# Second batch norm split between GpSimd and the last vector add, all normalised chunks on ScalarE, pair loop unrolled

## Chip, cores and metric

One core of one Trainium2 chip. The metric is device time in microseconds (us) of one execution of the whole program; lower is better. Engines are called by their names in the profile: PE is TensorE, PEld its weight loads, DVE the vector engine, ACT the scalar engine, POOL GpSimd, SP the sync engine, which issues the plain DMAs.

## What is computed

The input x holds 16 images of 512 channels and 64x64 pixels, float32. Two residual layers follow one another:

```
x = x + L0(gn(x))   # per pixel: similarity to 512 dictionary rows, best row; keep the pixel or take the row
x = x + L1(gn(x))   # sign, 3x3 depthwise conv, batch norm 1, sign, 1x1 conv, batch norm 2
batchnorm(y) = y * inv + (b - m * inv),  inv = g * rsqrt(v + eps)   # one pair of numbers per channel
```

`gn` is a group norm over 16 channels of an image. The part that is changed is batch norm 2 and the addition of its result to x: `x + pw * inv + bias`, where `pw` is the result of the 1x1 convolution, and the place where one copy of the normalised x of layer 0 is made.

## The kernel before

An image lies in SBUF as `X[128, 2, 4, 4096]`: two halves (one image each, used in turn) and four channel chunks k. A program period p runs 32 steps, and in it layer 0 of image p (the `match` part) goes beside layer 1 of image q = p-1 (the `before` part), while the statistics of image p+1 are gathered (`more`). Period 0 has no layer 1, period 16 (`NI`) no layer 0. Steps 0 to 31 make eight blocks b of four steps t each; block b is 8 rows (512 pixels) of the image. Every engine has its own list of instructions, written out in this order by hand, and the engines meet through counting semaphores only, so an instruction that waits holds all that stands behind it on its engine.

Layer 0, for block b+1 while block b is matched: each step takes one channel chunk. `norm_chunk` writes the normalised chunk in float32 to `g_ring` (two deep): on ACT (L439) in blocks 0, 1, 6 and 7 (`NORMED_BY_ACT`), on DVE (L682) in blocks 2 to 5. `high` (ACT, L446) writes it again as float16, `low` (POOL, L366) subtracts the two, `square` (ACT, L455) and `add_squares` (POOL, L359) build the norm of the pixels. The squares of a block are made at its steps 1, 2 and 3, two of them at step 3 (`SQUARES`). PE multiplies three times (L903 to L905), DVE takes the best match (`top` L697, `where` L702, then four tiny instructions in `choose`, L710 to L716, at the last step of a block), and POOL fetches the chosen rows by four indirect DMAs (`gather`, L375). They are transposed back by PE (L930), merged and added by DVE (`keep` L724, `residual` L732) from three steps later on.

Layer 1 runs in 16 units i = 4u + k, u being a quarter and k the channel chunk, at steps 8 (units 0, 1), 9 (units 2, 3), 10 (unit 4) and so on to 21 (unit 15): `signs` on ACT (L480, L482) a step ahead, `pack` on DVE (L745 to L749), nine depthwise matmuls (`depthwise`, L946), `round_lower` on DVE (L763) with `carry` (L755), a matmul that takes the lower half off (`take_lower_off`, L953), and two `mids` on ACT (L494). Each step from 10 to 25 then has two products (`pointwise`, L962), each four matmuls into one of two PSUM banks `pwp`. Product (u, m) covers output chunk n = m % 4 of the block u (m < 4) or u + 4 (m >= 4). One step later come `second_norm` on ACT (L503, in place in PSUM) and `finish` on DVE (L772, `X += pwp`); both stand first in their engine's step. PE may overwrite a bank only when the finish two products before is done (`out_ok`). `products_of(s)` gives the products of step s: (0,0) and (0,1) at step 10, (0,2) and (0,3) at 11, (1,2) and (1,3) at 15, (2,2) and (2,3) at 19, (3,2) and (3,3) at 23.

POOL's list in a block (b < 7) is: low for k = 0, 1, 2, first add of squares, low for k = 3, two more adds of squares, gather. Periods 1 to 14 are seven passes of a loop (`Fori`) over two periods each on every engine; counts to wait for are computed in registers there. `wait_apart` puts a wait on a semaphore that is always set (`begun`) ahead of the others.

Of the kernel before, what the change touches and what calls it, by code (L numbers as in the profile page):

```python
# [44 lines left out]
NB = 8  # L45
# [30 lines left out]
SQUARES = {1: (0,), 2: (1,), 3: (2, 3)}  # L76
NORMED_BY_ACT = (0, 1, NB - 2, NB - 1)
SCALE_AT = 29
# [15 lines left out]
def at_least(engine, sem, value):  # L94

    if isinstance(value, int) and value <= 0:
        return
    engine.wait_ge(sem, value)


def wait_apart(engine, begun, *waits):

    waits = [(sem, value if isinstance(value, int) else engine.to_reg(value)) for sem, value in waits]
    engine.wait_ge(begun, 1)
    for sem, value in waits:
        at_least(engine, sem, value)


def conv_net(nc, x, dic, w_dw, w_pwT, bn, out):
# [5 lines left out]
    with ctx:  # L117
# [91 lines left out]
        const_in = sem("const_in")  # L209
        begun = sem("begun")  # L210
        table_in = sem("table_in")
# [42 lines left out]
        pw_ok = sem("pw_ok")  # L254
        y_ok = sem("y_ok")
        out_ok = sem("out_ok")
# [22 lines left out]
        def _(sp):  # L279
# [38 lines left out]
            with sp.Fori(0, NI // 2 - 1) as pair:  # L318
                p = pair * 2 + 1
                period(p, 1, True)  # L320
                period(p + 1, 0, True)
# [8 lines left out]
        def _(pool):  # L330
            pool.memset(g_ring[:, 0, :], 0.0).then_inc(zero_ok, 1)
            pool.sem_inc(begun, 1)
            pool.memset(ident[:], 0.0).then_inc(id_ok, 1)
# [28 lines left out]
            def low(p, b, k):  # L362
# [4 lines left out]
                                   ALU.subtract).then_inc(lo_ok, 1)  # L367

            def gather(p, b):

                s = b % 2
                wait_apart(pool, begun, (pick, cnt(p, b, 4, 4)),
                                        (back_ok, cnt(p, b - 1, KC)))
# [29 lines left out]
            for k in range(1, KC):  # L403
                add_squares(0, 0, k)
            period(0, True)
            with pool.Fori(0, NI // 2 - 1) as pair:
                p = pair * 2 + 1
                period(p, True)
                period(p + 1, True)
            period(NI - 1, False)  # L410


        @block.scalar
        def _(act):
# [56 lines left out]
            def signs(q, half, i):  # L471

                u, k = i // KC, i % KC
                r0, r1 = rows_of(u)
                wait_apart(act, begun,
                           (mean_step, 2 * q + 2 if i == 0 else 0),
                           (pack_ok, q * CS + i - 1 if i >= 2 else 0))
# [10 lines left out]
            def mids(q, i, h):  # L488

                u, k = i // KC, i % KC  # L490
                wait_apart(act, begun,
                           (lower_ok if h else upper_ok, q * CS + i + 1),
                           (pw_ok, q * 2 * CS + 2 * KC * (u - 1) if u >= 2 else 0))
# [5 lines left out]
            def second_norm(q, u, m):  # L499

                n = m % KC
                act.wait_ge(pw_ok, q * 2 * CS + (2 * KC * u + m + 1))
                a.activation(pwp[m % 2][:], pwp[m % 2][:], ACT.Identity, bias=bn_b[:, 1, n:n + 1],  # L503
                             scale=bn_i[:, 1, n:n + 1]).then_inc(y_ok, 1)

# [57 lines left out]
            period(0, 0, False, True, True)  # L563
            with act.Fori(0, NI // 2 - 1) as pair:
# [8 lines left out]
        def _(dve):  # L573
# [53 lines left out]
            def chunk_stats(p, half, b, k):  # L627

                wait_apart(dve, begun, (loaded[b][k * PARTS[b] // KC], 16 * (p + 1)))
                v.bn_stats(bn6[:, k, b, :], X[:, half, k, px(b)]).then_inc(stat_bn, 1)  # L630

            def group_means(p):


                n = p * STAT_STEPS
                wait_apart(dve, begun, (stat_bn, NB * KC * (p + 1)))
# [40 lines left out]

            def norm_chunk(p, half, b, k):


                at_least(dve, lo_ok, cnt(p, b, KC, max(k - 1, 0)))
                v.tensor_scalar(g_ring[:, k % 2], X[:, half, k, px(b)], gm[:, k:k + 1],  # L682
                                aff_g[:, 0, k:k + 1], ALU.subtract, ALU.mult).then_inc(g_ok, 1)

            def take_norm(p, b):
# [8 lines left out]
            def top(p, b, t):  # L694

                wait_apart(dve, begun, (sim_ok, cnt(p, b, NT, t + 1)))
                v.max(tops[:, b % 2, t], sim[t % 2][:]).then_inc(top_ok, 1)  # L697

            def where(p, b, t):

                wait_apart(dve, begun, (top_ok, cnt(p, b, NT, t + 1)))
                v.max_index(top_at[:, b % 2, t], tops[:, b % 2, t], sim[t % 2][:]).then_inc(top_used, 1)  # L702
# [16 lines left out]
            def keep(p, half, b, k):  # L719

                wait_apart(dve, begun, (kept_ok, cnt(p, b, 1, 1)),
                                       (gsel_ok, cnt(p, b, KC, k + 1)),
# [12 lines left out]
            def pack(q, i):  # L735
# [3 lines left out]
                up, low = halves[:, i % 2, 0, 0:r1 - r0], halves[:, i % 2, 1, 0:r1 - r0]  # L739
                wait_apart(dve, begun,  # L740
                           (sign_ok, q * CS + i + 1),
                           (carried, q * (CS - KC) + (i - KC + 1) if u else 0),
# [104 lines left out]
            period(0, 0, False, True, True)  # L847
            with dve.Fori(0, NI // 2 - 1) as pair:
                p = pair * 2 + 1
# [7 lines left out]
        def _(pe):  # L857
# [81 lines left out]
            def depthwise(q, i):  # L939
                k = i % KC  # L940
                wait_apart(pe, begun,
                           (pack_ok, q * CS + i + 1),
                           (mid_ok, 2 * (q * CS + i - 1) if i >= 2 else 0))
# [12 lines left out]
            def pointwise(q, u, m):  # L956

                n = m % KC
                wait_apart(pe, begun, (mid_ok, 2 * (q * CS + KC * (u + 1)) if m == 0 else 0),
                                      (out_ok, q * 2 * CS + (2 * KC * u + m + 1)))  # L960
# [40 lines left out]
            pe.wait_ge(dve_setup, 5)  # L1001
            with pe.Fori(0, NI // 2 - 1) as pair:
                p = pair * 2 + 1
# [30 lines left out]
```

## Time and profile before

| what | value |
|---|---|
| median of 3 runs | 3224.39 us |
| lowest, highest run | 3218.11, 3225.27 us |
| span of the profiled execution, first to last instruction | 3218.5 us |
| busy DVE, PE, ACT, POOL | 2856.3, 2766.3, 2437.7, 1612.4 us |
| mean granted clock of PE, share of full | 0.964 |
| DMA | 409.64 MB, mean 127 GB/s |

The profiled execution is one of its own: 3218.5 us is its span; the time around the span is not in the profile, and the runs lie between 0.4 us below that span and 6.8 us above it. Busy time is the time in which an engine had an instruction under way; matmul ends are modelled, and neighbouring instructions overlap a little. A time in the trace counts from the start of the span.

### The profile page before, as it was taken

How to read it: one execution, taken by the hardware profiler on the slowest of the kernel's cores; microseconds unless marked ns; L12 is line 12 of the kernel's file. 1: busy time of each engine (PE TensorE's matmuls, PEld its weight loads, DVE VectorE, ACT ScalarE, POOL GpSimd, SP SyncE). 2: the span in 40 equal slices, each digit the busy share in tenths (PEclk: the TensorE clock that was granted, in tenths of full speed). 3: DMA queues.
4: the chain of work that ended last, by engine and by line, in shares of the span. 5: the costliest groups of instructions: out<-in, count | busy, mean ns of one | idle time of the engine just before them, and what ended most of it. 6: DMA issues, size and time to landing. Idle time of an engine off the chain costs nothing.

```text
span 3218.5 us, 53006 instructions
## 1 busy us (share of the span) xinstructions
PE 2766.3 (86%) x14338; PEld 1359.2 (42%) x14448; DVE 2856.3 (89%) x6379; ACT 2437.7 (76%) x3554; POOL 1612.4 (50%) x1422
## 2 busy tenths in 40 slices
PE   3779899798988989889798897989989798897978
PEld 1334444344444444444344443444444344443443
DVE  6989989898998989989898898989989799898975
ACT  4559688686877868778696786868878687886968
POOL 3754454545545454464645546455454554645440
PEclk9999999999999999999999999999999899999989
DMA  6214425244252543515344252442515335253232
GB/s 249 65 53 133 158 93 190 71 139 150 92 192 59 171 126 112 178 49 186 112 139 153 77 190 86 136 153 92 197 53 174 120 115 183 59 184 99 92 105 105
DMA packets 180248, 409.64 MB, mean 127 GB/s; under 512 B 15041, under 2 KB 15041, under 8 KB 179906
## 3 DMA queue, kind: packets, MB, share of 16 engines
q1 hardware_dynamic: 138962, 271.64, 24.8%
q0 software_dynamic: 40960, 134.25, 13.9%
q8 instruction: 132, 2.16, 0.3%
q14 instruction: 194, 1.59, 0.2%
HBM read 271.62 MB, written 135.27 MB: 126 GB/s over the span
## 4 chain that ended last, share of the span: by engine, by line
PE 39%; DVE 25%; issue 14%; DMA 10%; ACT 7%; POOL 3%; DVEq 1%; SPq 1%; ACTq 0%; another core or an unknown queue 0%; POOLq 0%
PE dwp L946 9%; DMA out<-X 8%; PE pwp L962 7%; PE sim L903 5%; PE sim L904 5%; PE sim L905 5%; PE back L930 5%; DVE bn L630 4%; DVE X L732 3%; DVE X L772 3%; DVE top_at L702 3%; ACT halves L482 2%; DMA X<-in_x 2%; DVE tops L697 2%; ACT g_hi L446 1%
## 5 line engine op out<-in xcount | busy, mean ns | idle before, releaser
L366 POOL TENSOR_TENSOR g_lo<-g_ring,g_hi 128x512 f16<-128x512 f32 x512 | 596.9, 1171 | 1040.8 <-DVE g_ring L682 664.7
L903 PE MATMUL sim<-dT_hi,g_hi 128*128 128x512 f16 x2048 | 799.1, 390 | 67.8 <-POOL g_lo L366 56.6
L904 PE MATMUL sim<-dT_lo,g_hi 128*128 128x512 f16 x2048 | 799.5, 390 | 0.0
L905 PE MATMUL sim<-dT_hi,g_lo 128*128 128x512 f16 x2048 | 797.5, 389 | 0.0
L375 POOL DMA_INDIRECT rows<-table,row_at x512 | 497.0, 971 | 295.3 <-issue 265.4
L946 PE MATMUL dwp<-plane,diag 128*128 128x512 bf16 x2304 | 552.3, 386 | 30.3 <-DVE plane L749 17.5
L467 ACT ACTIVATE g_sel<-X,aff 128x512 f32<-128x512 f32 x512 | 411.1, 803 | 219.7 <-DVE back L724 219.7
L962 PE MATMUL pwp<-mid,pw 128*128 128x512 fp8e4 x2048 | 485.4, 380 | 17.8 <-DVE X L772 7.7
L697 DVE MAX8 tops<-sim 128x8 f32<-128x512 f32 x512 | 354.3, 692 | 138.0 <-PE sim L905 135.1
L503 ACT ACTIVATE pwp<-pwp,bn_b,bn_i 128x512 f32<-128x512 f32 x512 | 377.2, 744 | 111.3 <-PE pwp L962 92.8
L724 DVE COPY_PREDICATED back<-misc,g_sel 128x512 f32<-128x512 int32 x512 | 353.9, 691 | 88.9 <-PE back L930 79.7
L455 ACT ACTIVATE sq_ring<-X,aff_q 128x512 f32<-128x512 f32 x512 | 396.6, 801 | 27.2 <-POOL sq_sum L359 27.2
L446 ACT ACTIVATE g_hi<-X,aff_g 128x512 f16<-128x512 f32 x512 | 410.3, 801 | 7.2 <-PE sim L905 7.2
L930 PE MATMUL back<-ident,rows 128*128 128x128 f32 x2048 | 329.2, 286 | 94.4 <-DVE X L732 88.5
L359 POOL TENSOR_TENSOR sq_sum<-sq_sum,sq_ring 128x512 f32<-128x512 f32 x256 | 346.7, 1354 | 95.6 <-ACT sq_ring L455 83.9
L630 DVE BATCH_NORM_STATS2 bn<-X 128x6 f32<-128x512 f32 x512 | 324.8, 680 | 34.9 <-DMA X<-in_x 34.3
L702 DVE FIND_INDEX8 top_at<-tops,sim 128x8 uint32<-128x512 f32 x512 | 352.8, 689 | 0.0
L772 DVE TENSOR_TENSOR X<-pwp,X 128x512 f32<-128x512 f32 x512 | 329.8, 678 | 24.8 <-ACT pwp L503 24.0
L732 DVE SCALAR_TENSOR_TENSOR X<-back,X 128x512 f32<-128x512 f32 x512 | 344.9, 674 | 0.7
L946 PEld LDWEIGHTS dwp<-plane,diag 128*128 128x128 fp8e4 x2304 | 219.6, 98 | 285.3 <-issue 69.8
L482 ACT ACTIVATE halves<-X,neg_mean 128x512 fp8e4<-128x512 f32 (+2 forms) x512 | 338.3, 709 | 0.0
L903 PEld LDWEIGHTS sim<-dT_hi,g_hi 128*128 128x128 f16 x2048 | 205.4, 100 | 295.9 <-issue 89.1
(99 smaller groups left out, 3262.9 us busy)
## 6 DMA issues: line engine op xcount, KB each, us to landing
X<-in_x SPq DMA_DIRECT2D x96, 1024.0 KB, 5.6
out<-X SPq DMA_DIRECT2D x96, 1024.0 KB, 4.8
X<-in_x SPq DMA_DIRECT2D x64, 512.0 KB, 4.1
out<-X SPq DMA_DIRECT2D x64, 512.0 KB, 4.8
rows<-table,row_at POOLq DMA_INDIRECT x512, 3.8
rows<-in_L_conv_negative_dict SPq DMA_DIRECT2D x1, 1024.0 KB, 5.9
X<-in_L_conv_w_pw SPq DMA_DIRECT2D x1, 1024.0 KB, 7.9
bnv<-in_L_conv_g SPq DMA_DIRECT2D x2, 2.0 KB, 6.3
```

The source lines that it names most:

```text
L366: pool.tensor_tensor(g_lo[:, b % 2, k], g_ring[:, k % 2], g_hi[:, b % 2, k], ALU.subtract).then_inc(lo_ok, 1)
L375: pool.indirect_dma_start(rows[:, s, t, :], None, table[:, :], bass.IndirectOffsetOnAxis(row_at[:, s, t:t + 1], 0)).then_inc(gathered[s], 16)
L446: a.activation(g_hi[:, s, k], X[:, half, k, px(b)], ACT.Identity, bias=aff_g[:, 1, k:k + 1], scale=aff_g[:, 0, k:k + 1]).then_inc(hi_ok, 1)
L630: v.bn_stats(bn6[:, k, b, :], X[:, half, k, px(b)]).then_inc(stat_bn, 1)
L702: v.max_index(top_at[:, b % 2, t], tops[:, b % 2, t], sim[t % 2][:]).then_inc(top_used, 1)
L732: v.scalar_tensor_tensor(xv, back[:], 1.0, xv, ALU.mult, ALU.add, accum_out=x_sums[:, k, b:b + 1]).then_inc(x1_ok, 1)
L903: t_.matmul(sim[t % 2][:], g_hi[:, s, k, px_t], dT_hi[:, k], start=(k == 0), stop=False)
L904: t_.matmul(sim[t % 2][:], g_hi[:, s, k, px_t], dT_lo[:, k], start=False, stop=False)
L905: last = t_.matmul(sim[t % 2][:], g_lo[:, s, k, px_t], dT_hi[:, k], start=False, stop=(k == KC - 1))
L930: last = t_.transpose(back[:, t * P:(t + 1) * P], rows[:, s, t, k * P:(k + 1) * P], ident[:])
L946: last = t_.matmul(dwp[i % 2][:], diag[:, k, tap], plane[:, k, dy:dy + ROWS, dx:dx + W], start=(tap == 0), stop=(tap == 8))
L962: last = t_.matmul(pwp[m % 2][:], pw[:, k, n * P:(n + 1) * P], mid[:, u % 2, k, m // KC], start=(k == 0), stop=(k == KC - 1))
```

## The change

GpSimd adds the shift of batch norm 2 (`bn_b[:, 1]`) to X in place, one instruction of 128 x 1024 float32 on average for each unit (16 an image); `finish` becomes one instruction that multiplies `pwp` by the scale and adds X. `second_norm` goes from ACT. `norm_chunk` goes from DVE, so ACT makes the chunks of all blocks. The loops over pairs are unrolled, and waits name constants, without `begun`.

```diff
-NORMED_BY_ACT = (0, 1, NB - 2, NB - 1)
 def at_least(engine, sem, value):
-    if isinstance(value, int) and value <= 0:
-        return
-    engine.wait_ge(sem, value)
-def wait_apart(engine, begun, *waits):
-    waits = [(sem, value if isinstance(value, int) else engine.to_reg(value)) for sem, value in waits]
-    engine.wait_ge(begun, 1)
+    if value > 0:
+        engine.wait_ge(sem, value)
+def wait_all(engine, *waits):
     for sem, value in waits:
         at_least(engine, sem, value)
...
+            def add_bias(q, half, i):
+                u, k = i // KC, i % KC
+                r0, r1 = rows_of(u)
+                pool.wait_ge(sign_ok, q * CS + i + 1)
+                xv = X[:, half, k].rearrange("p (h r w) -> p h (r w)", h=2, w=W)[:, :, r0 * W:r1 * W]
+                pool.tensor_scalar(xv, xv, bn_b[:, 1, k:k + 1], 1.0, ALU.add,
+                                   ALU.mult).then_inc(bias_ok, 1)
+            def add_biases(q, half, b):
+                for s in range(b * NT, (b + 1) * NT):
+                    for i in UNITS.get(s, []):
+                        add_bias(q, half, i)
...
-            def period(p, more):
+            def period(p, half, before, match, more):
                 for b in range(NB):
-                    if b + 1 < NB:
+                    if not match:
+                        add_biases(p - 1, 1 - half, b)
+                    elif b + 1 < NB:
                         for k in range(KC - 1):
                             low(p, b + 1, k)
                         add_squares(p, b + 1, 1)
                         low(p, b + 1, KC - 1)
                         add_squares(p, b + 1, 2)
                         add_squares(p, b + 1, 3)
+                        if before:
+                            add_biases(p - 1, 1 - half, b)
                         gather(p, b)
...
-            with pool.Fori(0, NI // 2 - 1) as pair:
+            for pair in range(NI // 2 - 1):
...
-                    if before:
-                        for u, m in products_of(s - 1):
-                            second_norm(q, u, m)
                     if match and b + 1 < NB:
-                        if b + 1 in NORMED_BY_ACT:
-                            norm_chunk(p, half, b + 1, t)
+                        norm_chunk(p, half, b + 1, t)
                         high(p, half, b + 1, t)
...
             def finish(q, half, u, m):
-                dve.wait_ge(y_ok, q * 2 * CS + (2 * KC * u + m + 1))
-                xv = X[:, half, m % KC, px(u + m // KC * NU)]
-                v.tensor_tensor(xv, pwp[m % 2][:], xv, ALU.add).then_inc(out_ok, 1)
+                n = m % KC
+                wait_all(dve, (pw_ok, q * 2 * CS + (2 * KC * u + m + 1)),
+                              (bias_ok, q * CS + (KC * u + n + 1)))
+                xv = X[:, half, n, px(u + m // KC * NU)]
+                v.scalar_tensor_tensor(xv, pwp[m % 2][:], bn_i[:, 1, n:n + 1], xv, ALU.mult,
+                                       ALU.add).then_inc(out_ok, 1)
...
-                    if match and b + 1 < NB and b + 1 not in NORMED_BY_ACT:
-                        norm_chunk(p, half, b + 1, t)
```

The loops of the four other engines are unrolled in the same way.

## Rows read from the trace of the kernel before

**Rows 1.** The page: busy time, and the shares of the chain that ended last.

```profile
PE 2766.3 (86%) x14338; PEld 1359.2 (42%) x14448; DVE 2856.3 (89%) x6379; ACT 2437.7 (76%) x3554; POOL 1612.4 (50%) x1422
...
PE 39%; DVE 25%; issue 14%; DMA 10%; ACT 7%; POOL 3%; DVEq 1%; SPq 1%; ACTq 0%; another core or an unknown queue 0%; POOLq 0%
```

**Rows 2.** Busy time in two stretches of period 7: from:to, length, busy by engine, clock.

```profile
1427.50:1469.50 42.00, 41.48 (x222) 20.60 (x223) 37.52 (x81) 37.26 (x55) 16.42 (x14) 1.00 0.37 126
1469.50:1501.50 32.00, 29.03 (x152) 14.20 (x153) 31.43 (x67) 27.65 (x41) 13.43 (x12) 1.00 0.49 165
```

**Rows 3.** Groups by line and shape: busy us, mean ns of one, idle before and its releasers.

```profile
L366 POOL TENSOR_TENSOR g_lo<-g_ring,g_hi 128x512 f16<-128x512 f32 x512 | 596.9, 1171 | 1040.8 <-DVE g_ring L682 664.7 <-ACT g_hi L446 359.7 <-issue 10.5
...
L503 ACT ACTIVATE pwp<-pwp,bn_b,bn_i 128x512 f32<-128x512 f32 x512 | 377.2, 744 | 111.3 <-PE pwp L962 92.8
...
L732 DVE SCALAR_TENSOR_TENSOR X<-back,X 128x512 f32<-128x512 f32 x512 | 344.9, 674 | 0.7
L772 DVE TENSOR_TENSOR X<-pwp,X 128x512 f32<-128x512 f32 x512 | 329.8, 678 | 24.8 <-ACT pwp L503 24.0
...
L682 DVE TENSOR_SCALAR g_ring<-X,gm,aff_g 128x512 f32<-128x512 f32 x256 | 154.1, 602 | 1.2 <-POOL g_lo L366 1.2
...
L346 POOL TENSOR_SCALAR minus<-ident 128x128 bf16<-128x128 f32 x1 | 0.5, 541 | 0.0
L331 POOL MEMSET g_ring<- 128x512 f32 x1 | 0.5, 525 | 0.3 <-POOLq L1016 0.3
```

**Rows 4.** Timeline of PE, steps 11, 12 of period 7, start of period 9: start, length, instruction.

```profile
1442.00 1.89 PE L962 MATMUL pwp<-mid,pw 128*128 128x512 fp8e4 x8
...
1446.32 0.38 PE L953 MATMUL dwp<-lower,minus 128*128 128x512 bf16 x1
...
1765.49 0.38 PE L903 MATMUL sim<-dT_hi,g_hi 128*128 128x512 f16 x1 [3.24 <-POOL g_lo L366]
```

**Rows 5.** Timeline of DVE, step 11 of period 7.

```profile
1437.20 1.36 DVE L772 TENSOR_TENSOR X<-pwp,X 128x512 f32<-128x512 f32 x2 [0.87 <-ACT pwp L503]
...
1440.95 0.54 DVE L682 TENSOR_SCALAR g_ring<-X,gm,aff_g 128x512 f32<-128x512 f32 x1
...
1443.22 0.68 DVE L763 TENSOR_SCALAR lower<-dwp 128x512 bf16<-128x512 f32 x1
```

**Rows 6.** Timeline of ACT, step 11 of period 7.

```profile
1439.63 0.78 ACT L494 ACTIVATE mid<-dwp,bn_b,bn_i 128x512 fp8e4<-128x512 f32 x1 [0.36 <-remote]
...
1442.24 1.51 ACT L455 ACTIVATE sq_ring<-X,aff_q 128x512 f32<-128x512 f32 x2
```

**Rows 7.** Timeline of POOL, steps 11, 15 and 19 of period 7.

```profile
1443.20 3.05 POOL L359 TENSOR_TENSOR sq_sum<-sq_sum,sq_ring 128x512 f32<-128x512 f32 x2 [0.49 <-ACT sq_ring L455]
...
1471.35 3.06 POOL L359 TENSOR_TENSOR sq_sum<-sq_sum,sq_ring 128x512 f32<-128x512 f32 x2 [0.47 <-ACT sq_ring L455]
...
1501.93 2.64 POOL L359 TENSOR_TENSOR sq_sum<-sq_sum,sq_ring 128x512 f32<-128x512 f32 x2
```

**Rows 8.** Timeline of DVE, steps 16, 19 and 20 of period 7.

```profile
1474.39 1.27 DVE L772 TENSOR_TENSOR X<-pwp,X 128x512 f32<-128x512 f32 x2
...
1502.13 1.12 DVE L712 SCALAR_TENSOR_TENSOR taken<-q_min,n 128x4 f32<-128x4 f32 x1
...
1506.93 1.27 DVE L772 TENSOR_TENSOR X<-pwp,X 128x512 f32<-128x512 f32 x2
```

**Rows 9.** Busy time at the start of period 9, just behind an idle PE.

```profile
1766.40:1769.80 3.40, 3.40 (x10) 1.28 (x9) 0.39 (x1) 1.91 (x3) 2.28 (x3) 0.50 0.14 28
```

**Rows 10.** Timeline of DVE, last and first best-match of two neighbouring periods, twice.

```profile
1568.63 0.70 DVE L697 MAX8 tops<-sim 128x8 f32<-128x512 f32 x1 [0.73 <-PE sim L905]
...
1573.66 0.69 DVE L697 MAX8 tops<-sim 128x8 f32<-128x512 f32 x1
...
1761.69 0.70 DVE L697 MAX8 tops<-sim 128x8 f32<-128x512 f32 x1 [0.73 <-PE sim L905]
...
1770.04 0.70 DVE L697 MAX8 tops<-sim 128x8 f32<-128x512 f32 x1 [3.25 <-PE sim L905]
```

More of the change, by code:

```diff
@@ L209, in conv_net @@
         const_in = sem("const_in")
-        begun = sem("begun")
         table_in = sem("table_in")
@@ L254, in conv_net @@
         pw_ok = sem("pw_ok")
-        y_ok = sem("y_ok")
+        bias_ok = sem("bias_ok")
         out_ok = sem("out_ok")
@@ L317, in _ @@
                     load(1, 1, b, i)
-            with sp.Fori(0, NI // 2 - 1) as pair:
+            for pair in range(NI // 2 - 1):
                 p = pair * 2 + 1
@@ L331, in _ @@
             pool.memset(g_ring[:, 0, :], 0.0).then_inc(zero_ok, 1)
-            pool.sem_inc(begun, 1)
             pool.memset(ident[:], 0.0).then_inc(id_ok, 1)
@@ L367, in low @@
                                    ALU.subtract).then_inc(lo_ok, 1)
+            def add_bias(q, half, i):
[9 more added lines that the diff above has]
+                        add_bias(q, half, i)
             def gather(p, b):
                 s = b % 2
-                wait_apart(pool, begun, (pick, cnt(p, b, 4, 4)),
+                wait_all(pool, (pick, cnt(p, b, 4, 4)),
                                         (back_ok, cnt(p, b - 1, KC)))
@@ L404, in _ @@
                 add_squares(0, 0, k)
-            period(0, True)
-            with pool.Fori(0, NI // 2 - 1) as pair:
+            pool.wait_ge(dve_setup, 3)
+            period(0, 0, False, True, True)
+            for pair in range(NI // 2 - 1):
                 p = pair * 2 + 1
-                period(p, True)
-                period(p + 1, True)
-            period(NI - 1, False)
+                period(p, 1, True, True, True)
+                period(p + 1, 0, True, True, True)
+            period(NI - 1, 1, True, True, False)
+            period(NI, 0, True, False, False)
         @block.scalar
@@ L474, in signs @@
                 r0, r1 = rows_of(u)
-                wait_apart(act, begun,
-                           (mean_step, 2 * q + 2 if i == 0 else 0),
+                wait_all(act, (mean_step, 2 * q + 2 if i == 0 else 0),
                            (pack_ok, q * CS + i - 1 if i >= 2 else 0))
@@ L490, in mids @@
                 u, k = i // KC, i % KC
-                wait_apart(act, begun,
-                           (lower_ok if h else upper_ok, q * CS + i + 1),
+                wait_all(act, (lower_ok if h else upper_ok, q * CS + i + 1),
                            (pw_ok, q * 2 * CS + 2 * KC * (u - 1) if u >= 2 else 0))
@@ L497, in mids @@
                              saturate=False).then_inc(mid_ok, 1)
[L499 to L504, printed above, removed]
             def first_chunks(p, half, ks):
@@ L563, in _ @@
             period(0, 0, False, True, True)
-            with act.Fori(0, NI // 2 - 1) as pair:
+            for pair in range(NI // 2 - 1):
                 p = pair * 2 + 1
@@ L627, in chunk_stats @@
             def chunk_stats(p, half, b, k):
-                wait_apart(dve, begun, (loaded[b][k * PARTS[b] // KC], 16 * (p + 1)))
+                wait_all(dve, (loaded[b][k * PARTS[b] // KC], 16 * (p + 1)))
                 v.bn_stats(bn6[:, k, b, :], X[:, half, k, px(b)]).then_inc(stat_bn, 1)
@@ L635, in group_means @@
                 n = p * STAT_STEPS
-                wait_apart(dve, begun, (stat_bn, NB * KC * (p + 1)))
+                wait_all(dve, (stat_bn, NB * KC * (p + 1)))
                 for k in range(KC):
@@ L676, in group_scale @@
                 dve.wait_ge(stat, n + 9)
[L678 to L683, printed above, removed]
             def take_norm(p, b):
@@ L694, in top @@
             def top(p, b, t):
-                wait_apart(dve, begun, (sim_ok, cnt(p, b, NT, t + 1)))
+                wait_all(dve, (sim_ok, cnt(p, b, NT, t + 1)))
                 v.max(tops[:, b % 2, t], sim[t % 2][:]).then_inc(top_ok, 1)
             def where(p, b, t):
-                wait_apart(dve, begun, (top_ok, cnt(p, b, NT, t + 1)))
+                wait_all(dve, (top_ok, cnt(p, b, NT, t + 1)))
                 v.max_index(top_at[:, b % 2, t], tops[:, b % 2, t], sim[t % 2][:]).then_inc(top_used, 1)
@@ L719, in keep @@
             def keep(p, half, b, k):
-                wait_apart(dve, begun, (kept_ok, cnt(p, b, 1, 1)),
+                wait_all(dve, (kept_ok, cnt(p, b, 1, 1)),
                                        (gsel_ok, cnt(p, b, KC, k + 1)),
@@ L739, in pack @@
                 up, low = halves[:, i % 2, 0, 0:r1 - r0], halves[:, i % 2, 1, 0:r1 - r0]
-                wait_apart(dve, begun,
-                           (sign_ok, q * CS + i + 1),
+                wait_all(dve, (sign_ok, q * CS + i + 1),
                            (carried, q * (CS - KC) + (i - KC + 1) if u else 0),
@@ L847, in _ @@
             period(0, 0, False, True, True)
-            with dve.Fori(0, NI // 2 - 1) as pair:
+            for pair in range(NI // 2 - 1):
                 p = pair * 2 + 1
@@ L940, in depthwise @@
                 k = i % KC
-                wait_apart(pe, begun,
-                           (pack_ok, q * CS + i + 1),
+                wait_all(pe, (pack_ok, q * CS + i + 1),
                            (mid_ok, 2 * (q * CS + i - 1) if i >= 2 else 0))
@@ L958, in pointwise @@
                 n = m % KC
-                wait_apart(pe, begun, (mid_ok, 2 * (q * CS + KC * (u + 1)) if m == 0 else 0),
+                wait_all(pe, (mid_ok, 2 * (q * CS + KC * (u + 1)) if m == 0 else 0),
                                       (out_ok, q * 2 * CS + (2 * KC * u + m + 1)))
@@ L1001, in _ @@
             pe.wait_ge(dve_setup, 5)
-            with pe.Fori(0, NI // 2 - 1) as pair:
+            for pair in range(NI // 2 - 1):
                 p = pair * 2 + 1
```

## The prediction

> **What bounds the kernel now.** I read the page first, then windows inside one period, then the timelines of all engines around the places that the change touches. The page has DVE at 89% and PE at 86%, and a chain that passes from one to the other [rows 1]. That is an average over two regimes. In steps 9 to 14 of period 7, PE is busy 41.5 of 42.0 us while DVE has 37.5: PE bounds there, at about 6.9 us a step. In the 32 us behind it, steps 15 to 18, DVE is busy 31.4 us and PE 29.0: DVE bounds [rows 2]. So taking work from DVE pays in the second stretch only, and work from ACT hardly anywhere; but a wait put into either list is paid at once in both, because neither has room.
>
> **What is removed.** ACT loses 512 second norms of 0.744 us, 377 us, and its waits for them [rows 3]. ACT was not the bound there; I cost the removal at nothing but for the latency: DVE waited 24.0 us in all for that result [rows 3], 1.5 an image; half of it should turn into a wait on PE, so 0.7 is gained. DVE loses 256 chunks, 154.1 us busy [rows 3]. One takes 0.54 us undisturbed [rows 5], and a neighbour overlaps by about 0.09 (two adds of 0.68 take 1.27 [rows 8]), so 0.45 of DVE's list. Four of the 16 in an image lie at steps 4 to 7, where DVE leads: -1.8 us. Four lie at steps 8 to 11, four at 12 to 15 and four at 16 to 19; of these, six (steps 14 to 19) are in DVE's stretch, the rest under PE or the other engines.
>
> **What is added on ACT.** 256 chunks. Two activations take 1.51 us, one 0.80, so one more in a row costs 0.71 [rows 6]. From step 10 they replace two second norms each. At steps 8 and 9 there were none, and ACT makes the signs and first mids that PE's depthwise products wait for: 2 x 0.71 = 1.4 us on the path. At 4 to 7 I take it as hidden, since ACT waits at step 7 anyway for the mean of layer 1.
>
> **The finish.** An add becomes a scalar_tensor_tensor on one PSUM and one SBUF input, of which `residual` is an example: 674 ns against 678 [rows 3]. Nothing. A bound above: each of 512 could read its per-channel scalar for 0.1 us more, 3 an image.
>
> **What is added on POOL.** 256 in-place tensor_scalar of on average 1024 columns. No such row exists. Below stands one that only writes: 525 ns for 512, so 1.05 us. A two-input subtract takes 1171 ns for 512, so 2.34. The only tensor_scalar takes 541 ns for 128, so 4.3 us if it scaled, most of it surely fixed cost [rows 3]. It is nearest to the middle of the first two (one read, one write): 1.7 us. 435 us on an engine with 1600 idle, so load is no question; the place is. The Trainium skill, GPSIMD Engine Reference, section 4.1, calls one-input elementwise work on GpSimd "roughly line-rate", which would make it an estimated 0.9 us. By that price the sum below ends at about 3290 us instead of 3375; no row here decides.
>
> **The wait that takes the place of the old one.** This is the main term. Finish now also waits for the shift of its unit. The shifts of a block's units stand on POOL behind the last add of squares of the block, and that add needs the squares ACT makes last in step 4b+3. But finish (0,0) stands first in step 11, and its unit 0 is shifted at the end of block 2, that is, behind the squares of this same step 11. In period 7, finish (0,0) ran at 1437.20 [rows 5]; the squares ended at 1442.24 + 1.51 = 1443.75 [rows 6], the adds at 1446.25 [rows 7]: 9.05 us later. ACT can't be earlier, as its mids at 1439.63 wait for a matmul of the same step [rows 6]. Now with 1.7 us:
>
> - The first square is done at 1443.1; two adds of 1.3 (2.64 for two [rows 7]) end at 1445.7. Shift 0 ends at 1447.4, shift 1 at 1449.1, the two finishes at 1448.1 and 1449.8. Before, they were over at 1438.56: DVE stands 11.2 us longer.
> - PE reached product (0,2) at 1442.00 [rows 4] and needs finish (0,0): it stops for some 6 us, gets its second bank at 1449.8 and begins step 12 at 1450.7 instead of 1443.7.
> - There it needs `lower` of unit 5, which stands in DVE's list behind all of step 11 and ended at 1443.90 [rows 5]. It moves by 11.2, less 0.45 for the chunk and 1.0 for two waits on PE in between that vanish: 1453.7. PE took it at 1446.32 [rows 4]. PE is then 7.4 us late, in its own stretch, and nothing gives that back.
> - DVE's four tiny `choose` instructions meet POOL's shifts 2 to 5. Where they meet an add of squares now, one of them takes 1.12 us for 4 columns [rows 8] and ends with the POOL instruction [rows 7]. I take 2.0 us for the four; between 0 and 6.
>
> Step 11 so costs 9.4 us an image. At step 16, finish (1,2) and the end of the adds coincide now (1474.39 against 1474.41 [rows 8, 7]): shifts 6 and 7 hold the pair until 1478.5 instead of 1475.7, 2.8 us, against 4 x 0.45 = 1.8 saved behind it: +1.0. What the two chunks of steps 14 and 15 save is lost in the wait. At step 20, the adds end at 1504.57 and finish stands at 1506.93 [rows 7, 8]: the second of the pair is 0.5 late. Step 24 has two shifts in the same place; I take 1.0. The gather behind the shifts starts up to 8 us later in block 2; the transposes that read them come three steps, some 21 us, behind the choice, so that hides it as long as a shift stays under 3 us.
>
> **Clock.** After PE sat idle for 3.24 us at the start of period 9 [rows 4] the trace has 3.4 us at a granted clock of 0.50, that is 1.2 instead of 2.4 GHz [rows 9]; that costs 1.7 us of matmuls. A stop of 6 us at step 11 can bring this on; I take 1.0 an image (0 to 3).
>
> **Unrolling.** From the last to the first best match between periods it takes 5.03 us inside the loop body and 8.35 us across its end [rows 10]: 3.3 us, seven times, -23 us. The register waits I cost at nothing: they run on the sequencers ahead of instructions that are longer. If the 14% of issue in the chain [rows 1] fell by a tenth, that would be -45 us, the bound.
>
> **Sum.** An image: 9.4 + 1.4 + 1.0 + 0.5 + 1.0 + 1.0 - 1.8 - 0.7 = 11.8 us. Fifteen periods have both layers: 177. Less 23 for the loop and 3 for the first period (16 chunks off DVE, where it only partly bounds): +151 on the span of 3218.5, 3369.5. The median of the runs is 5.9 above that span: 3375 us, 4.7% slower.
>
> **Rivals.**
>
> - The stall is smaller: a shift takes 1.05 us, `choose` is hardly hit and the clock holds. Per image 1.3 + 0.7 less at step 11, 1.3 at 16, 0.8 at 20 and 24, 1.0 clock and a little of issue: 6.5 us, so +72: 3296 us. For it: no row has the price of a shift. 0.15.
> - POOL becomes the bound of blocks 2 to 4: a shift takes 3.5 us or more. Six of them are 21 us in a block of 28 us in which POOL's four subtracts of 1.17 and three adds of 1.3 take 8.6 us already [rows 3, 7]; the gather and the lows come late as well. Twice 1.8 more at step 11, 16, 20 and 24 and 2 for `choose`, 16 us more an image: about 3600 us. For it only the 541 ns row. 0.05.
> - Faster: step 11's wait costs nothing. This needs shift 0 ready when PE reaches product (0,2), less one finish, at 1441.3, 6.1 us before the time worked out; from there on the sum changes sign. It could come if the periods re-settle with ACT and POOL a whole step ahead of DVE and PE. Then 16 x 0.45 = 7.2 us an image less what PE caps (4 chunks, 1.8), 1.4 for ACT, gives -4.7: 3224 - 70 - 26 = 3128 us. Against it: the squares of step 11 stand behind mids that need PE's own step 11. 0.07.
> - The wait is real and DVE's 7.2 us, the loop and the registers (-45) pay for nearly all of it: within 0.2% of before, 3224 us. 0.03.
>
> **Numbers.** My forecast has 0.70. A measurement of this kernel can tell some 0.2% from no change. Faster 0.07, same 0.03, slower 0.90. Range 3265 to 3490 us: the lower end takes in the cheap shift with part of the issue gain, the upper end a shift of 2.3 us (+0.6 each: 5 us an image, 75) with a half clock at every image (+1.4 an image, 20).
>
> **What would show it.** Right: a wait of DVE's finish on POOL of about 10 us, once an image, 15 times, near 150 us in all, with POOL's tensor_scalar of 1.7 us named as releaser; PE waiting for that finish at `pwp`, 6 us each; a step 11 of 16 us instead of 7; smaller waits at 16, 20 and 24. DVE's busy share falls below 85% though it has less to do. The wrap between all periods is near 5 us. Wrong: shifts above 3 us; no wait of X on POOL above 3 us, which would mean that I misread the order on POOL; or a step 11 no longer than its neighbours.

## Result and profile after

The changed kernel took 3403.5 us (median of 4 runs, 3399.3 to 3409.1) against 3221.3 us before in the same comparison (3212.1 to 3225.3): ratio 1.056, 95% interval 1.053 to 1.059. It is 182 us slower. The forecast was 3375 us, in a range of 3265 to 3490.

The page of the changed kernel, its busy time and its chain, as in [rows 1]:

```profile
span 3397.5 us, 44613 instructions
...
PE 2795.1 (82%) x14448; PEld 1363.7 (40%) x14448; DVE 2777.3 (82%) x6123; ACT 2259.3 (66%) x3298; POOL 1882.3 (55%) x1678
...
PE 30%; DVE 29%; ACT 13%; DMA 10%; issue 9%; POOL 8%; SPq 0%; DVEq 0%; POOLq 0%; ACTq 0%
```

DVE has 79 us less to do and ACT 178 us less, yet the span grew: both, and PE, are idle longer. ACT and POOL, which had 7% and 3% of the chain that ended last, now have 13% and 8%. The groups by line and shape, against [rows 3]:

```profile
L766 DVE SCALAR_TENSOR_TENSOR X<-pwp,bn_i,X 128x512 f32<-128x512 f32 x512 | 360.6, 739 | 198.0 <-POOL X L367 195.1 <-PE pwp L954 2.4
...
L367 POOL TENSOR_SCALAR X<-X,bn_b 128x1024 f32<-128x1024 f32 x128 | 141.2, 1113 | 27.3 <-ACT halves L494 27.3
L367 POOL TENSOR_SCALAR X<-X,bn_b 128x1152 f32<-128x1152 f32 x64 | 77.5, 1225 | 18.2 <-ACT halves L494 18.2
```

The finish waited 24 us for the second norm before; now it waits 195.1 us for the shift. A shift takes 1.11 us, and the fused add 739 ns where the plain one took 678. The waits of the two engines in total (engine, line, what it waited for: us, times, longest):

```profile
DVE X L766 <- POOL X L367: 195.1, 62, 10.8
```

```profile
PE misc L911 <- DVE n L680: 260.4, 60, 9.7
```

Sixty of the sixty-two waits are the two finishes of step 11 and the two of step 16 in 15 periods: 169 us at step 11, 23.5 us at step 16. The two that are left make 2.7 us, so the finishes of steps 20 and 24 did not wait for a shift. PE's largest wait is larger still: 260 us for `n`, DVE's copy of the norms (`take_norm`), 145 of them at step 11; in all it was 98 us before, next to nothing of it at step 11. Where this comes from is seen in step 11 of period 7. The timeline of POOL, then DVE, then PE, for comparison with [rows 7], [rows 5] and [rows 4]:

```profile
1508.91 2.67 POOL L351 TENSOR_TENSOR sq_sum<-sq_sum,sq_ring 128x512 f32<-128x512 f32 x2 [3.82 <-ACT sq_ring L468]
1511.56 7.01 POOL L367 TENSOR_SCALAR X<-X,bn_b 128x1152 f32<-128x1152 f32 x6
```

```profile
1497.39 0.70 DVE L690 MAX8 tops<-sim 128x8 f32<-128x512 f32 x1 [1.11 <-PE sim L898]
...
1512.90 0.75 DVE L766 SCALAR_TENSOR_TENSOR X<-pwp,bn_i,X 128x512 f32<-128x512 f32 x1 [10.82 <-POOL X L367]
1514.10 0.75 DVE L766 SCALAR_TENSOR_TENSOR X<-pwp,bn_i,X 128x512 f32<-128x512 f32 x1 [0.45 <-POOL X L367]
1514.77 0.15 DVE L680 COPY n<-misc 128x4 f32<-128x4 f32 x1
1514.84 0.69 DVE L690 MAX8 tops<-sim 128x8 f32<-128x512 f32 x1
...
1524.12 0.70 DVE L690 MAX8 tops<-sim 128x8 f32<-128x512 f32 x1 [1.60 <-PE sim L898]
```

```profile
1505.01 0.38 PE L945 MATMUL dwp<-lower,minus 128*128 128x512 bf16 x1
1515.07 0.58 PE L911 MATMUL misc<-ident,kept 128*128 128x128 bf16 x4 [9.68 <-DVE n L680]
```

POOL's six shifts begin the moment the two adds of squares are over, and DVE stands 10.8 us, then 0.45 us, ahead of them. PE stops 9.7 us, but not at product (0,2): at the mask of the kept rows, four matmuls that overwrite the bank `misc` and so need DVE's copy of the norms, which stands right behind the two finishes in DVE's list. From the best match of step 10 to that of step 12 it takes 1524.12 - 1497.39 = 26.7 us. The same in the kernel before:

```profile
1431.55 0.70 DVE L697 MAX8 tops<-sim 128x8 f32<-128x512 f32 x1
...
1446.59 0.70 DVE L697 MAX8 tops<-sim 128x8 f32<-128x512 f32 x1 [0.27 <-PE sim L905]
```

That is 15.0 us: 11.7 lost. The clock follows the stop. Windows over the stop and over the depthwise products behind it:

```profile
1505.30:1515.50 10.20, 0.52 (x6) 0.46 (x6) 2.15 (x4) 5.53 (x8) 6.45 (x6) 0.67 0.00 0
1516.00:1519.60 3.60, 3.60 (x13) 1.48 (x11) 2.44 (x9) 0.00 (x0) 2.75 (x4) 0.58 0.00 0
```

PE is busy 0.5 of 10.2 us, and in the 3.6 us behind that its granted clock is 0.58 on average, mostly the lower level, 1.2 GHz.

A period can be cut by the starts of DVE's best matches (one a step). Means over periods 1 to 14, us, worked out from those starts, for this kernel and for all experiments below:

```
steps                     0-3   4-7   8-9 10-11 12-14 15-18 19-20 21-30    31  period
before                   16.9  17.2  15.8  15.0  21.0  30.8  16.4  56.3   6.2   195.7
after                    16.6  15.1  17.9  26.7  21.0  30.3  18.7  56.9   5.0   208.4
e3_unrolled_only         17.4  17.0  15.8  16.0  20.8  30.8  15.6  56.1   4.8   194.3
e4_unrolled_norm_act     17.4  14.2  18.2  15.0  21.0  28.8  15.6  55.8   4.9   190.9
e1_no_shift              16.7  15.3  17.9  15.0  21.0  30.6  14.3  56.6   5.0   192.4
e7_no_shift_plain_add    16.6  15.0  17.9  15.0  21.0  30.3  14.9  55.6   5.0   191.4
e9_late_shift_aside      16.8  15.6  17.8  15.0  21.9  30.9  15.7  56.5   4.9   195.1
e8_half_shift            16.6  15.0  17.9  26.1  21.0  29.0  15.4  56.8   5.0   202.8
e6_take_first            16.6  15.1  17.9  24.0  20.5  30.2  14.4  56.0   5.0   199.7
e2_shift_early           16.7  15.4  25.4  15.0  21.0  32.4  15.7  56.4   5.0   203.0
e5_shift_spread          16.6  15.1  19.0  16.1  22.2  32.8  17.0  56.7   5.0   200.5
e10_spread_take_first    17.0  16.0  18.8  15.0  21.1  32.5  16.9  57.0   5.0   199.3
e11_norm_act_take_first  17.6  14.0  18.2  15.0  21.0  28.8  14.8  55.9   4.9   190.4
```

From before to after a period grew by 12.7 us: steps 10 and 11 by 11.7, 19 and 20 by 2.3, 8 and 9 by 2.1, while 4 to 7 gained 2.1 and the wrap 1.2.

Steps 19 and 20 are not a matter of a wait. In period 7, DVE there has these lines (three tiny instructions of `choose` in step 19, a copy of 64 columns in step 20), and POOL the three below them:

```profile
1578.50 1.08 DVE L703 SCALAR_TENSOR_TENSOR q_min<-tops 128x4 f32<-128x4 f32 x1
1579.62 1.05 DVE L705 SCALAR_TENSOR_TENSOR taken<-q_min,n 128x4 f32<-128x4 f32 x1
1580.70 1.08 DVE L708 TENSOR_SCALAR kept<-taken 128x4 bf16<-128x4 f32 x1
...
1588.80 2.63 DVE L740 TENSOR_SCALAR plane<-seam 128x64 bf16<-128x64 bf16 x1
```

```profile
1576.88 2.68 POOL L351 TENSOR_TENSOR sq_sum<-sq_sum,sq_ring 128x512 f32<-128x512 f32 x2 [4.50 <-ACT sq_ring L468]
1579.54 4.64 POOL L367 TENSOR_SCALAR X<-X,bn_b 128x1024 f32<-128x1024 f32 x4
...
1589.11 2.27 POOL L358 TENSOR_TENSOR g_lo<-g_ring,g_hi 128x512 f16<-128x512 f32 x2
```

Where POOL was not at work, each of the three took 0.16 or 0.17 us in step 11 and the copy of 64 columns 0.17 us at the least. Here they stand beside POOL's adds and shifts, and the copy ends with POOL's second subtract. Below they are called collisions; they occur in the kernel before as well [rows 8]. In the mean of periods 1 to 14, the three instructions and the copies of the seam take 6.1 us in steps 19 and 20 of the changed kernel, and 1.6 us in the kernel without shifts: 4.4 us, which is the whole difference between 18.7 and 14.3 in the table.

The wrap of periods 8 and 9, 8.35 us in [rows 10], is now as short as the others, from 1858.30 to 1863.28, 4.98 us. The kernel before has six wraps of the loop, of 6.9 to 9.3 us, not seven: behind the last pass it takes 5.02 us. Over 5.03 us the six have 16.8 us in all.

### The profile page after: what moved, and what is told of

The parts are those of the page before. It is cut to its first block, busy times and chain, and to the rows that moved or that the text cites. A ratio compares the mean times of both kernels' runs of the same rounds, so it can differ in the third digit from the quotient of the medians.

```text
span 3397.5 us, 44613 instructions
## 1 busy us (share of the span) xinstructions
PE 2795.1 (82%) x14448; PEld 1363.7 (40%) x14448; DVE 2777.3 (82%) x6123; ACT 2259.3 (66%) x3298; POOL 1882.3 (55%) x1678
## 4 chain that ended last, share of the span: by engine, by line
PE 30%; DVE 29%; ACT 13%; DMA 10%; issue 9%; POOL 8%; SPq 0%; DVEq 0%; POOLq 0%; ACTq 0%
PE dwp L938 8%; DMA out<-X 8%; PE pwp L954 5%; DVE bn L630 5%; DVE X L766 4%; PE sim L896 4%; PE sim L897 4%; PE sim L898 4%; ACT halves L494 4%; DVE X L725 3%; POOL sq_sum L351 3%; DVE back L717 3%; PE back L923 3%; POOL rows L382 3%; DVE tops L690 3%
## 5 line engine op out<-in xcount | busy, mean ns | idle before, releaser
L938 PE MATMUL dwp<-plane,diag 128*128 128x512 bf16 x2304 | 573.1, 397 | 74.3 <-DVE plane L741 42.9
L351 POOL TENSOR_TENSOR sq_sum<-sq_sum,sq_ring 128x512 f32<-128x512 f32 x256 | 336.8, 1316 | 342.5 <-ACT sq_ring L468 323.6
L766 DVE SCALAR_TENSOR_TENSOR X<-pwp,bn_i,X 128x512 f32<-128x512 f32 x512 | 360.6, 739 | 198.0 <-POOL X L367 195.1
L452 ACT ACTIVATE g_ring<-X,aff_g 128x512 f32<-128x512 f32 x512 | 410.7, 802 | 140.6 <-POOL g_lo L358 75.9
L505 ACT ACTIVATE mid<-lower,bn_b,bn_lower 128x512 fp8e4<-128x512 bf16 x256 | 206.6, 807 | 308.5 <-DVE lower L755 308.3
L505 ACT ACTIVATE mid<-dwp,bn_b,bn_i 128x512 fp8e4<-128x512 f32 x256 | 198.0, 773 | 218.2 <-PE dwp L945 218.2
```

The lines of the kernel that those rows point to most:

```text
L766: v.scalar_tensor_tensor(xv, pwp[m % 2][:], bn_i[:, 1, n:n + 1], xv, ALU.mult, ALU.add).then_inc(out_ok, 1)
L938: last = t_.matmul(dwp[i % 2][:], diag[:, k, tap], plane[:, k, dy:dy + ROWS, dx:dx + W], start=(tap == 0), stop=(tap == 8))
```

## The experiments

Times are medians; each was compared with runs of the kernel before on the same chip (medians of 3217.4, 3212.6 and 3214.6 us in the three comparisons), so a difference of a few us between two experiments of different comparisons says nothing. The 95% interval of each ratio stands in brackets.

**Without the shifts.** The output lacks the shift. Edit to the changed kernel (the calls in the last period go too, the arguments of the waits are shortened here):

```diff
-                        if before:
-                            add_biases(p - 1, 1 - half, b)
...
-                wait_all(dve, (pw_ok, ...), (bias_ok, ...))
+                wait_all(dve, (pw_ok, ...))
```

> The changed kernel without the shifts on GpSimd and without the wait for them (the output lacks the shift of batch norm 2). Theory: the late shift costs about 12 us in each of 15 periods at step 11 and some at 20, so 180 to 200 us go: 3190 to 3230 us, with no wait of finish above 3 us. Rival, load or collisions of GpSimd spread over the period: most of the time goes as well. Rival, the chunks moved to ScalarE or the slower finish (739 ns) are the cause: stays above 3300 us.

Measured: 3163.5 us, ratio 0.982 (0.975 to 0.989). More went than expected: 240 us against the changed kernel. Without the shifts, the change is faster than the kernel before, so chunks on ACT and the slower finish are not the cause. In steps, the 240 us are 11.7 us at steps 10 and 11 and 4.4 at 19 and 20, in 15 periods.

**Shifts early.** The same 256 shifts, each behind `low` of its own step (the loop over the four `low` is rewritten for that, not shown):

```diff
-                        if before:
-                            add_biases(p - 1, 1 - half, b)
+                            if before:               # behind low(p, b + 1, k)
+                                for i in UNITS.get(b * NT + k, []):
+                                    add_bias(p - 1, 1 - half, i)
```

> All 256 shifts stay on GpSimd, but each stands behind the subtract of its own step instead of behind the last add of squares of the block. Theory, it is the place and not the work: 3180 to 3240 us, finish waits for GpSimd under 10 us in all, step 11 is 7 us again. Rival, the work of 289 us and its collisions with VectorE are the cause: 3330 us or more, with the time near that of the changed kernel.

Measured: 3317.4 us, ratio 1.031 (1.023 to 1.038). My theory said 3180 to 3240, and it fell in part. No wait of DVE for a shift is left and steps 10 and 11 are 15.0 us again, but steps 8 and 9 grew from 17.9 to 25.4. DVE's copy of the edge rows in this kernel:

```profile
L738 DVE TENSOR_SCALAR plane<-edge 128x64 bf16<-128x64 fp8e4 x64 | 127.2, 1988 | 1.7 <-ACT halves L495 1.7
```

The copy of 64 columns takes 2.0 us in the mean, in the changed kernel 0.6. But the mean hides what happens: 49 of the 64 take about 0.19 us, and one an image, at step 9, takes up to 7.88 us. In period 7, DVE's copy and what POOL does meanwhile:

```profile
1451.39 7.86 DVE L738 TENSOR_SCALAR plane<-edge 128x64 bf16<-128x64 fp8e4 x1
```

```profile
1451.00 1.16 POOL L358 TENSOR_TENSOR g_lo<-g_ring,g_hi 128x512 f16<-128x512 f32 x1
1452.13 2.42 POOL L367 TENSOR_SCALAR X<-X,bn_b 128x1152 f32<-128x1152 f32 x2
1454.53 1.14 POOL L358 TENSOR_TENSOR g_lo<-g_ring,g_hi 128x512 f16<-128x512 f32 x1
1455.66 2.41 POOL L367 TENSOR_SCALAR X<-X,bn_b 128x1152 f32<-128x1152 f32 x2
1458.05 1.14 POOL L358 TENSOR_TENSOR g_lo<-g_ring,g_hi 128x512 f16<-128x512 f32 x1
```

No semaphore is named here: the copy has started and ends 0.06 us after the last of seven POOL instructions that run without a gap, three subtracts and four shifts, and PE waits for the plane that DVE makes behind it. In the changed kernel the same copy met only two subtracts and took 1.94 us. The Trainium skill (GPSIMD Engine Reference, Key points) says that GpSimd shares its SBUF interfaces with the vector engine and contends with two-port modes and with two SBUF inputs; these rows agree with it in that a copy from SBUF to SBUF was held, while instructions that read PSUM kept their length (the best match 693 ns, the finish 738). In which mode the copy ran, no row tells. Steps 15 to 18 grew too, by 1.8 us against the kernel without shifts; there one carry copy (132 columns) an image took up to 5.09 us.

**Only the unrolling**, on the kernel before, in all five lists:

```diff
-            with pool.Fori(0, NI // 2 - 1) as pair:
+            for pair in range(NI // 2 - 1):
```

> The kernel before with its five pair loops unrolled and nothing else. From the wraps (8.35 against 5.03 us, seven of them) 15 to 30 us faster: 3190 to 3206 us. Rival, register waits were part of the issue time of the chain: 40 us or more faster.

Measured: 3199.6 us, ratio 0.994 (0.990 to 0.998), against 3217.4 before: 18 us, near the 16.8 of the six wraps, and no more.

**Unrolling and all chunks on ACT**, batch norm 2 as it was:

```diff
-NORMED_BY_ACT = (0, 1, NB - 2, NB - 1)
+NORMED_BY_ACT = tuple(range(NB))
```

> The kernel before, unrolled, with the chunks of blocks 2 to 5 on ScalarE as well; batch norm 2 stays as it was. Against the unrolled kernel alone: ScalarE has 2 second norms and one more chunk in each of steps 10 to 19, so if it is nearly full there (37.3 of 42 us busy) it becomes the bound: +1 to +3 us a period, 3210 to 3250 us. Rival: VectorE's 0.45 us a chunk pays, 3160 to 3190 us.

Measured: 3149.1 us, ratio 0.977 (0.971 to 0.983). My theory that ACT would become the bound fell; it was the rival. Steps 4 to 7 lose 2.8 us and 15 to 18 lose 2.0 against the unrolled kernel, steps 8 and 9 grow by 2.4; there ACT's new chunk stands ahead of the signs and mids, which is taken as the reason but was not tested alone. This is faster than both kernels of the case, with the second norm still on ACT.

**Plain add.** As without the shifts, and the scale is left out too (the output lacks both):

```diff
-                v.scalar_tensor_tensor(xv, pwp[m % 2][:], bn_i[:, 1, n:n + 1], xv, ALU.mult,
-                                       ALU.add).then_inc(out_ok, 1)
+                v.tensor_tensor(xv, pwp[m % 2][:], xv, ALU.add).then_inc(out_ok, 1)
```

> As e1_no_shift, and the last add is a plain tensor_tensor again (the output lacks shift and scale of batch norm 2). The fused form took 739 ns against 678, 61 ns by 32 an image, 2.0 us. If that lies wholly on the path: 3132 us; if TensorE's stretches hide half: 3148; if it doesn't matter: 3163 us.

Measured: 3148.1 us, ratio 0.978 (0.973 to 0.984). The 61 ns cost some 15 us, half of their 31; steps 21 to 30 have most of it. With no batch norm 2 at all, on any engine but for this add, the time is that of the kernel which keeps the second norm on ACT (3149.1): it was hidden there.

**Late shifts with nobody waiting.** The changed kernel's shifts in their place and size, on a tile of their own (`dump`, filled once at the start), each behind the one before it; the output lacks the shift:

```diff
-                xv = X[:, half, k].rearrange("p (h r w) -> p h (r w)", h=2, w=W)[:, :, r0 * W:r1 * W]
+                n = q * CS + i
+                if n > 0:
+                    pool.wait_ge(bias_ok, n)
+                xv = dump[:, 0:2 * (r1 - r0) * W].rearrange("p (h c) -> p h c", h=2)
                 pool.tensor_scalar(xv, xv, bn_b[:, 1, k:k + 1], 1.0, ALU.add,
...
-                              (bias_ok, q * CS + (KC * u + n + 1)))
```

> The changed kernel with its shifts in their late place and of their size, but on a tile of their own that nobody reads, and finish doesn't wait for them (the output lacks the shift). GpSimd's load and its collisions stay, the wait goes. Theory: the wait is nearly all of the 240 us between 3404 and 3164: 3165 to 3200 us. Rival, load and collisions: 3280 us or more.

Measured: 3197.2 us, ratio 0.994 (0.991 to 0.998). The wait alone is 3403.5 - 3197.2 = 206 us of the 240; POOL's load and its collisions, where nobody waits, are the other 34. The medians come from different comparisons, so this split is good to about 10 us. And the 206 us hold more than the standstill itself: in the table steps 10 and 11 make 176 of them, and steps 19 and 20, whose collisions fall otherwise without the wait (15.7 against 18.7), another 46.

**Half the shift.** The changed kernel with each shift on the upper half of the image (the lower half lacks it):

```diff
+                xv = xv[:, 0]
                 pool.tensor_scalar(xv, xv, bn_b[:, 1, k:k + 1], 1.0, ALU.add,
```

> The changed kernel, each shift on the upper half of the image only (half of the columns; the lower half lacks the shift). Theory: the hold at step 11 is nearly all waiting for the squares, so halving the shift takes only about 2 x 0.5 us off it, 1 to 2 us a period with the steps behind: 3370 to 3390 us, the longest wait of finish still 10 us. Rival: length of the shifts sets the cost: half of 240 us goes, 3290 us.

Measured: 3328.9 us, ratio 1.035 (1.029 to 1.041), 75 us less than the changed kernel, where I expected 15 to 35. Both theories missed. A shift of 512 columns takes 735 ns in the mean, half of all shifts 687 ns or less. Steps 10 and 11 fell by 0.6 only, as expected, and the longest wait of a finish stayed 10.3 us. But 15 to 18 fell by 1.3, of which 0.8 is a shorter wait of the finishes of step 16, and 19 and 20 by 3.3, where no finish waits: there the seam copies take 0.4 us instead of 2.9 and one of `choose` 0.16 instead of 1.06. Shorter shifts moved DVE and POOL against each other, and the collisions were missed.

**The copy of the norms first.** The changed kernel, with `take_norm` ahead of the two finishes in DVE's list:

```diff
+                    if match and t == NT - 1:
+                        take_norm(p, b)
                     if before:
                         for u, m in products_of(s - 1):
                             finish(q, old, u, m)
...
-                        if t == NT - 1:
-                            take_norm(p, b)
```

> The changed kernel with VectorE's copy of the norms (take_norm) ahead of the two finishes of its step. In the changed kernel TensorE stops at the mask of kept rows in step 11, for 9.7 us, because that copy stands behind the held finish. Theory: with the copy ahead TensorE runs on through the transposes and the depthwise products of step 11 and stops only at product (0,2), as the prediction had it; step 11 gets 1 to 3 us shorter, 3360 to 3390 us, and the wait of the mask on the copy falls from 260 us below 130. Rival: VectorE's list alone sets the time of the step, no change, 3400 us.

Measured: 3277.1 us, ratio 1.018 (1.013 to 1.024): 126 us less than the changed kernel, far more than the 15 to 45 that I gave it. The waits of DVE and of PE:

```profile
DVE X L766 <- POOL X L367: 166.0, 63, 8.8
```

```profile
PE pwp L954 <- DVE X L766: 99.1, 29, 5.7
PE misc L911 <- DVE n L680: 63.4, 32, 5.5
```

PE now stops at the product, for 5.7 us, and the mask waits 63 instead of 260 us, not at all at step 11. The gain lies in steps 10 and 11 (2.7 us), 12 to 14 (0.5), 19 and 20 (4.3) and 21 to 30 (0.9). Only the first two, 3.2 us a period or some 48 of the 126 us, are the stop at the mask of step 11 and what follows at once. In 19 and 20 the gain is again in the lengths of DVE's tiny instructions: the seam copies 0.7 us instead of 2.9, `q_min` and `taken` 0.4 instead of 2.1. DVE begins `choose` of step 19 in period 7 1.0 us after the adds of squares begin, and 1.6 us after in the changed kernel. The order of one copy so was worth 126 us, but a good half of that came by which instructions of POOL the others happened to meet, and another kernel can't count on it.

**Shifts one a step**, steps 9 to 23, at step 10 two (the last pair of lines is against the edit of the early shifts):

```diff
+SHIFTS = {9: [0], 10: [1, 2], 11: [3], 12: [4], 13: [5], 14: [6], 15: [7], 16: [8], 17: [9], 18: [10],
+          19: [11], 20: [12], 21: [13], 22: [14], 23: [15]}
...
-                                for i in UNITS.get(b * NT + k, []):
+                                for i in SHIFTS.get(b * NT + k, []):
```

> Shifts on GpSimd one a step, from step 9 (unit 0) and 10 (units 1, 2) to 23 (unit 15), each still ahead of its finish by a step or nearly so. Behind it: with all shifts early (3317 us), step 9 grew to 16.8 us against 9.3 without shifts, and the 64-column copies of the edge rows on VectorE took 1988 ns against 602. Theory A, collisions of VectorE's SBUF instructions with shifts in a row: spread out, most of the 7.5 us of step 9 go, 3190 to 3250 us. Rival B, the bulk of GpSimd's added work whatever its place: 3300 us or more. Rival C, a wait of finish comes back at steps 11 or 12 as the shifts are late: over 20 us of waits on GpSimd in the trace.

Measured: 3278.1 us, ratio 1.018 (1.011 to 1.024), between the theories. Steps 8 and 9 are 19.0 instead of 25.4, so collisions with shifts in a row had been the cost there. But the third possibility came true as well, 34.6 us of waits on GpSimd, one at step 11 of each period:

```profile
DVE X L769 <- POOL X L369: 34.6, 15, 2.3
```

And DVE's carry copies (132 columns) now meet shifts more often, 1056 ns in the mean: 81 of 192 take over 0.5 us and 29 over 4 us, where the kernel without shifts has 44 and none:

```profile
L750 DVE TENSOR_SCALAR plane<-plane 128x132 bf16<-128x132 bf16 x192 | 202.8, 1056 | 0.0
```

**Both orders.** Shifts one a step and the copy of the norms first (the two edits above).

> One shift a step (as in e5_shift_spread, 3278 us) with VectorE's copy of the norms ahead of the finishes. The mask waits 100 us for that copy in e5; theory: some 40 to 60 us of it go, 3220 to 3240 us, still above the kernel with second norms on ScalarE (3149) because VectorE's copies of 132 columns meet the shifts (1056 ns each against 184 undisturbed, 192 of them: 167 us). Rival: the waits at the mask were all, 3170 us.

Measured: 3260.2 us, ratio 1.014 (1.007 to 1.021): 18 us by the medians, half of what I gave. The mask's wait for the copy is 103.5 us in all, 100.0 without the edit, yet it moved: at steps 11, 19 and 23, where finishes stand ahead of the copy, it fell from 46 to 11 us, and at step 27, where none stands, it rose from 54 to 93. The waits of the finishes for shifts fell to 4.8 us, and the carry copies to 701 ns in the mean, so what the 18 us are made of was not taken apart.

**The best order on the best kernel.** Unrolled, all chunks on ACT, the second norm on ACT, the copy first.

> The unrolled kernel with all chunks on ScalarE and batch norm 2 as before (3149 us), with the copy of the norms ahead of the finishes. Theory: nothing holds the finishes there, so at most the copy comes 1.3 us sooner at steps 11, 15, 19 and 23 where the mask waits for it: 3115 to 3149 us. Rival: VectorE now waits for the norms itself before it adds: 3150 to 3165 us.

Measured: 3143.0 us (3137.1 to 3146.0), ratio 0.977 (0.971 to 0.984), against 3149.1 (3146.6 to 3151.0) without the copy first. This is the lowest median, 2.3% below the kernel before; but the ratios of the two are the same, so the order of the copy is not shown to gain anything here.

Not tried: the split with late shifts and the chunks of blocks 2 to 5 still on DVE. By the lists it would stand still: the shift of unit 0 stands behind the squares and the `low` of step 11, that `low` needs DVE's chunk of step 11, and DVE's chunk stands behind the finish that waits for the shift. By the same lists, moving the chunks to ACT is what makes the late place possible at all.

## Why the prediction was right in the main, and where it was not

**The wait and its place: right.** Finish (0,0) was to stand until the shift behind the squares of its own step. It was forecast that DVE would be held 11.2 us longer; the trace has 10.8 and 0.45 us, and 0.87 was waited there before. The run with nobody waiting puts 206 of 240 us on this wait and what it moves.

**Where PE stops: wrong.** The step "PE reached product (0,2) ... and needs finish (0,0): it stops for some 6 us" overlooked what stands behind the finishes in DVE's list and who waits for it. PE stopped at the mask, 9.7 us. With the copy moved ahead the forecast's picture comes true, 5.7 us at the product, and steps 10 and 11 cost 9.0 us more than before, close to the forecast's 9.4; the stop at the mask is the other 2.7 of the 11.7 measured.

**The price of a shift: mis-sized.** 1.7 us was taken; it is 1.11 for 1024 columns. The rule of the Trainium skill that one-input work on GpSimd is roughly line-rate (GPSIMD Engine Reference, section 4.1) was the better guide: the medians for 448 to 1152 columns go from 633 to 1222 ns, 0.84 ns a column and 0.26 us besides. The cheap shift did not bring the forecast's 3290 us, as the missed stop and the collisions of steps 19 and 20 made up for it.

**`choose` and the shifts: right in kind, wrong in place.** 2.0 us was given at step 11; there nothing was lost, as the shifts ended at 1518.57 when `choose` began. At step 19, for which nothing was given, three of its instructions took 3.2 us instead of 0.5, and a seam copy of step 20 took 2.6. The forecast had 0.5 there, for a late finish; no finish was late, and steps 19 and 20 grew by 2.3 us (4.4 against the kernel without shifts). Against that kernel it is a larger term than the stop at the mask.

**Steps 16 and 24: too high.** 1.0 each. The finishes of step 16 waited 1.6 us a period, yet steps 15 to 18 are 0.5 shorter; those of step 24 did not wait, and 21 to 30 are 0.6 longer.

**The finish at nothing: wrong, within its bound.** The example, with a constant as scalar, took 674 ns; with a scalar per channel it takes 739. It costs some 15 us.

**The second norm gone from ACT: nothing.** 0.7 us an image was forecast as gain. Without any of batch norm 2 but the add it takes 3148.1 us, and 3149.1 with the second norm on ACT.

**Smaller terms.** ACT's two chunks at steps 8 and 9: 1.4 forecast, 2.1 measured (2.4 without the split). DVE's chunks at steps 4 to 7: -1.8 forecast, -2.1. Unrolling: -23 forecast, -18; the forecast multiplied one wrap of 3.3 us by seven, where six wraps had 16.8 in all. Clock: 1.0 forecast; at step 11 nine depthwise matmuls took 3.46 us instead of 2.13, so 1.3.

The sum came out near partly by luck, since misses of both signs met: 10.2 us a period with the loop's share was forecast, 12.7 measured. And the change held a gain that the forecast did not see as a version of its own: its own terms for the chunks (-1.8, +1.4 and the 1.8 inside step 16) make 2.2 us an image, 33 us; moved alone they gave 50.

## To carry to other kernels

Where an in-order engine gets a new wait, list everything queued behind the waiting instruction and who waits for each; here it was a copy of four columns that stopped PE. A helper's work has to be finished before its user comes, and a place that is merely late in the same step costs the whole chain of that step, whatever the helper's load. When work is put on GpSimd, look at the lengths of DVE's small copies one by one: a mean of 2.0 us was 49 copies of 0.2 and 15 of up to 7.9. Take a change of several parts apart: one part was worth 50 us, another cost 250, and the operation that was moved away had been hidden where it was.

## What the runs showed of the hardware

- A scalar_tensor_tensor of 128x512 with one PSUM and one SBUF input takes 739 ns with a per-partition scalar from SBUF and 674 ns with a constant (`residual`, which also sums up its result).
- GpSimd's in-place tensor_scalar on float32 takes 633 ns for 448 columns, 1114 for 1024 and 1222 for 1152 (medians).
- A DVE copy from SBUF to SBUF of 64 columns, 0.18 us alone, took 7.86 us beside seven GpSimd instructions without a gap and ended with the last; one of 128x132 took up to 5.09 us. The best match (693 ns), which reads PSUM, kept its length in the same run.
